# New orders of the engines' steps in a kernel of two mixtures of experts around a state-space mixer

**Profiler page.** The page is one execution under the profiler, slowest core; times in us unless marked ns, Lnnn a source line. Parts: engine busy times, 40 slices in busy tenths (PEclk is TensorE's granted clock), DMA queues, the critical chain, the costliest instruction groups (busy, mean ns, idle before and its releaser), DMA issues.

```text
span 517.6 us, 5949 instructions
## 1 busy us (share of the span) xinstructions
PE 480.1 (93%) x1705; PEld 292.6 (57%) x1705; DVE 363.4 (70%) x606; ACT 337.1 (65%) x532; POOL 306.2 (59%) x250
## 2 busy tenths in 40 slices
PE   2999999999999899999999979847999999999996
PEld 1666666466665466656456645324566666666563
DVE  2343134289999798999999999899998999531111
ACT  3454346986769976688986757756766666444432
POOL 2222020079993789996879977565999987330000
PEclk9999999999999799999999999979999999999999
DMA  7840030458996987689896578959888999007000
GB/s 229 228 155 2 0 124 0 136 196 236 268 232 118 242 233 221 180 173 259 193 248 257 136 162 174 225 126 245 194 219 222 260 257 188 0 0 225 0 0 23
DMA packets 33085, 85.23 MB, mean 165 GB/s; under 512 B 4134, under 2 KB 12764, under 8 KB 33052
## 3 DMA queue, kind: packets, MB, share of 16 engines
q1 hardware_dynamic: 25564, 57.58, 35.0%
q0 software_dynamic: 7488, 27.27, 28.3%
HBM read 56.13 MB, written 1.44 MB: 111 GB/s over the span
## 4 chain that ended last, share of the span: by engine, by line
PE 62%; issue 9%; DVE 9%; DMA 7%; POOL 6%; ACT 5%; DVEq 0%; POOLq 0%; ACTq 0%
PE ye_ps L559 30%; PE z_ps L548 25%; DMA y_odd<-read 4%; DVE d_ps L738 3%; DMA u<-read 3%; POOL inject L375 2%; DVE read L751 2%; PE yt_ps L573 2%; ACT d_ps L498 1%; DVE gexp L687 1%; ACT hid L437 1%; POOL u L393 1%; PE side_ps L527 1%; PE side_ps L596 1%; PE side_ps L515 1%
## 5 line engine op out<-in xcount | busy, mean ns | idle before, releaser
L559 PE MATMUL ye_ps<-hid,w 128*128 128x512 f32 x512 | 263.7, 597 | 1.1 <-DVE y_part L703 1.1
L437 ACT ACTIVATE hid<-z_ps,vec_cols 128x512 f32<-128x512 f32 x256 | 171.3, 682 | 99.6 <-PE z_ps L548 98.5
L548 PE MATMUL z_ps<-f_xhi,w_hi 128*128 128x512 f32 x256 | 180.2, 704 | 9.4 <-ACT hid L437 8.7
L375 POOL TENSOR_TENSOR inject<-dtu,b_bc 128x1024 f32<-128x1024 f32 x64 | 164.6, 2678 | 18.1 <-DVE dtu L733 11.9
L738 DVE TENSOR_TENSOR_SCAN d_ps<-d_ps,inject 128x512 f32<-128x512 f32 x128 | 153.4, 1220 | 12.6 <-ACT d_ps L498 8.8
L498 ACT ACTIVATE d_ps<-xpad,a_neg 128x512 f32<-128x512 f32 x128 | 86.9, 688 | 45.8 <-DVE read L751 42.2
L559 PEld LDWEIGHTS ye_ps<-hid,w 128*128 128x128 f32 x512 | 97.0, 190 | 25.1 <-ACT hid L437 1.5
L548 PE MATMUL z_ps<-f_xhi,w_lo 128*128 128x512 f32 x256 | 102.6, 401 | 0.0
L548 PE MATMUL z_ps<-f_xlo,w_hi 128*128 128x512 f32 x256 | 102.2, 399 | 0.1
L703 DVE SCALAR_TENSOR_TENSOR y_part<-ye_ps,vec_cols,mask_bc 128x512 f32<-128x512 f32 x64 | 47.1, 740 | 68.5 <-PE ye_ps L559 59.1
L360 POOL TENSOR_TENSOR y_part<-y_part 128x512 f32<-128x512 f32 x30 | 44.0, 1497 | 79.0 <-DVE y_part L703 78.9
(11 more groups left out here) (103 smaller groups left out, 342.8 us busy)
## 6 DMA issues: line engine op xcount, KB each, us to landing
mask_bc<-mask_dram SPq DMA_DIRECT2D x32, 512.0 KB, 6.8
b_bc<-bc_dram SPq DMA_DIRECT2D x32, 512.0 KB, 5.3
c_bc<-bc_dram SPq DMA_DIRECT2D x32, 512.0 KB, 6.1
u<-read POOLq DMA_DIRECT2D x28, 512.0 KB, 6.3
y_odd<-read POOLq DMA_DIRECT2D x24, 512.0 KB, 6.4
w<-in_L_ffn_W_dram SPq DMA_DIRECT2D x4, 512.0 KB, 7.1
b_bc<-in_L_ffn_W_dram SPq DMA_DIRECT2D x6, 256.0 KB, 6.1
xres<-in_L_attn_x_dram SPq DMA_DIRECT2D x4, 256.0 KB, 5.5
```

The source lines that it names most:

```text
L375: nc.gpsimd.tensor_tensor(inject[:, n % NINJ, :, :], dtu[:, m % 2, :, :], bcast, ALU.mult).then_inc(m_inject, 1)
L437: nc.scalar.activation(hid[:, n % NHB, :], z_ps[n % 2][:, :], ACT.Relu, bias=vec_cols[:, i:i + 1]).then_inc(f_relu, 1)
L548: mm = nc.tensor.matmul(z_ps[n % 2][:, :], w[:, i // HT, cols], v[:, g % 2, :], start=(k == 0), stop=(k == 2))
L559: nc.tensor.matmul(ye_ps[e % 2][:, :], w2[:, e % E, ht, :], hid[:, v % NHB, :], start=(ht == 0), stop=(ht == HT - 1)).then_inc(f_down, 1)
```

**Timings so far.**

- time, median of 3 (lowest to highest): 517.68 us (516.47 to 519.38)
- the profiled execution: its time, its span: 519.45 us, 517.6 us
- TensorE busy: 480.1 us, 93%
- VectorE busy: 363.4 us, 70%
- ScalarE busy: 337.1 us, 65%
- GpSimd busy: 306.2 us, 59%
- TensorE busy in 52 us from 208 / 260 / 312 / 364 us: 50.78 / 47.41 / 37.89 / 51.42 us
- VectorE busy in the same: 49.05 / 48.89 / 48.77 / 48.29 us
- the chain that ended last, by engine: TensorE 62%, issue 9%, VectorE 9%, DMA 7%, GpSimd 6%, ScalarE 5%

**Reference program.**

```python
x = x + 0.5 * ffn(layernorm(x))
x = x + mixer(layernorm(x))
x = x + 0.5 * ffn(layernorm(x))

# ffn
gate = x @ W_gate                                  # 8 experts
mask = softmax(where(gate >= second_largest, gate, -inf))
h = relu(einsum('bsd,edh->bseh', x, W1) + b1)      # H = 512
y = einsum('bseh,ehd->bsed', h, W2) + b2
return mean over e of (y * mask)

# mixer
xb, z = split(x @ in_proj_w)                       # 256 channels each
xb = silu(causal_depthwise_conv(xb, conv_w, conv_b))
dt = softplus(proj[:8] @ dt_proj_w + dt_proj_b);  b, c = proj[8:24], proj[24:40]   # proj = xb @ x_proj_w
state_t = exp(dt_t * a) * state + dt_t * b_t * u_t;  y_t = sum over 16 states of state_t * c_t
return ((y + D * xb) * silu(z)) @ out_proj_w
```

**Modification.** Only the five strings of `ORDER` are new. Each engine has the same steps as before, the same instructions, shapes and buffers; what differs is which step stands before which on its engine. The waits on semaphores follow from the letters and keep their rules.

```diff
--- before.py
+++ after.py
@@ -171,28 +171,28 @@
 
         ORDER = dict(
             sp="""
-                abbbbabbbcdeddebadedeebddbbdeecbeddaebbbeeedddedeebddacdeeebdbddbbeeddeeddeecdabedebedbbdeeddedaebde
-                bbbabbbfffbf""",
+                abbbbabbcbeedbddededabbeededdbbcddeeeedabddbbeeedddebaecbeddddebebbddeedeecddeabdebddebbeeddeedadebe
+                bbbafbbbbfff""",
             pool="""
-                aaagggbgcccgdcadcccddgcgcddcbdcgcdcdddcccgddccdfgdcegdccadcbddcccddcccggdddcdcdccgddccdgfdebcdcccddg
-                gcaddcccdddcccddccgdgdcdccdfcddcegdccaddccgddgcdcgcdcdcccddgcddgdfaggggg""",
+                aaggagbgacccdgccdcdccdcgdgdccbcddgcdddcccgddccdcfddecggcadccdbddccgdccgdddcdcccgdcddccgdcfddebcccddg
+                adccdccddgcdcdccdgcdgdcdccdgfcddcecdcgaddcccddcgcgddcdcgdcdccddgdfaggggg""",
             act="""
-                abaaacfffdffeffaaafbaffdffffffffgfffffffffffffeffbffffffhfijijffiikkllfdmffnnofoppffefsfrfffsrfqfrfs
-                fffrsffrfsrfffsrfffsrbffsrfffsffhrsffrffsfijsfijirfiskkllfdrmsffnrsnooppffreffsffrfsrfffsrffrqfsfffr
-                sfrfffbsffrshfffsdrfisrfjffrisjiffrsfifsfrfefkkllrmsffnsrfnofsofrppffrfsffrfsffrqsffrfffsfrhffsfirfs
-                ffjfsriffrjfisriffsbffrsfffsrkfkllrsffmrfdsnfrsnorofefsfrppsfrfsffrfsqffrsfffrsfffrsfrffsfrfsfffrsfb
-                frsfffrdsffesrffrffsffrsfffrsfffrsfffrsffrffsrfffsffffffffbfffdffeffffffffffffffffffffffffffff""",
+                aabcfaaaffdfeffffbffgfffdffffaaafffffeffffffffffffbfffffhijijfiiffkklfflmdnnoffoppfffrsffffrsqferffs
+                frffsfrffsrfsffbrsffffrsffrfffsrffhsriffsjifjsifrikfkllsmrffnsfrndoofsppffrfffrseffrffsfrsffqrsffrsf
+                ffsfrffbfrfsffrsfhffsriffsjdfrfsijfrfifsirffkkllfresfmfsnrfsnforoppfsfrffrsfffrqsffsfffrsfrfffrfshsf
+                fijfrsfirfffsrjisfffrfsfirffbrffskkllrfmsfrndrsnfsooerffsppffrsffffsfrfrfsffqsfrfsfffsrfsfrfffrsfrff
+                sbffrffrdsfferffsrfsfffrsfffrfsfrfsffrfsffrsffrffsffffffffbffdfffeffffffffffffffffffffffffffff""",
             pe="""
-                baeceeeedeeeaeeceeeeeeeeefeeeeedeefeeeeeeeefafeeeeegeehhcehheeiejjeedefeeeeeeeeeeeeefaeeeeeeefefeeee
-                eegeeeeheehehheceiejjeeffdeeeeeeeeeeefeekfeeeeeaeecegeeeheheeeheeheeefdeeiefjejeeeefeeeeeeeefeeeekeg
-                eeheeeeheehefeheaeeeeeceeeifeejjeedeeeffeeeeeeeeeeeeeeekfeeeeeaeeecefeedfeeeeeefeeeeeeeeeeeeeefeefee
-                eekeeeeaefeceeedeeefeeeeeeeeeeeeeeeeeffeeeeeeeeeeff""",
+                abeeceeedeeeaeeceeeeedeeeeeeffeeeeeeeeeeeeefafeeeegeehchhheeeeifjjeeedeeeeeeeeeeaeeeeeefeeeeeeeffeee
+                eeegeheeheheheceijejeeeffdeeeeeeeeeeeeekefefeeeaeeeeceegeeheheeefheeheeefeedijejeeeeeeeeefefeeeeeeke
+                egeeheheeeheeehfeeeeaeefeceeijjeedfeefeeeeeeeeeeeeeeeeekefeeefeeaeeeceeedeefeefeeeeeeeeefeeeeeeeeeee
+                efkeeeeaefeceedeeefeeeeeeefeeeeeeeeeeeeeeeeeefeeeff""",
             dve="""
-                bacdaaaebcfdebafffaaafffhfgicfjkdkkkkkefblmffnpqopnoqfnpoqfnopqnopqnfopfqnopnqogpinqfcpoqfnopjqnpqok
-                pfkqkkkkndopqnopqnfopelmfnqofpqnopnqopnoqffnpoqrbgnopnqifcopnqdpoqjffpqnopnoqfnpoqnpqokekkkkknopfqnp
-                qopnqofpfnqolmnpqofnopqnpoqgfinfpqorbjnpofqnpoqfkknopnqofpnqkkopqnpqcofknkopqdnpoqfnpoqenopqnopfqnlo
-                pnqmpoqgfnpfoqnopqnpofqnofpqnporqbnofpqnpocqnfpodqenpqoffnopnqopgqnpofqnfopqnpoqfnpoqnfopqnfopqtsfrb
-                cfdfegffffffffg""")
+                bacaadebcfaafdeffaafbfaffhgicjfdkkkkkfkeblmffpnoqnopfqnopqnopnqfopqnpoqfcnfopqnogpiqfnofpnqjopqnfpoq
+                kkpkkkqkndofpqnopqnopelmnofqfnpoqnopqnopqffnopqrpqbgfnopnoicfqnopqdpnqjopnqfopqnfopnqokfkkkkknpoeqnp
+                qofpqnopqnoflmpnoqfnpoqnopqgfpqinofpnqrobpqjnpokfnqofpkkqnopqnpfoqnokfpnqokcnokdpqfnopnoqepqnfopqnpo
+                qlmnpgqfofpnoqnpoqpfqnpqofpqnornobpfqnopqnofcpnofdqenpoqfnopqngpoqfnpofqnpoqnpofqnpofqnpoqnfopqtsfrb
+                fcdefgffffffffg""")
 
 
         def steps(engine):
```

**Forecast.** TensorE was taken to set the pace overall, the mixer's path through VectorE, GpSimd and adding DMAs from 260 to 364 us. Half of 10.4 us of holds counted: 517.7 less about 5 gives 512.5 us, between 504 and 520.5.

**Outcome.** Change in run time: +1.9%.

| | before | new orders |
|---|---|---|
| time, median (lowest to highest) | 518.53 us (516.47 to 519.55) | 529.51 us (526.88 to 531.90) |
| ratio, 95% interval | | 1.0194 (1.0144 to 1.0243) |
| the profiled execution: its time, its span | 519.45 us, 517.6 us | 531.90 us, 530.1 us |
| TensorE busy / not busy | 480.1 / 37.5 us | 489.9 / 40.2 us |
| mean granted clock of TensorE | 0.987 | 0.974 |

The kernel became 1.9% slower, 11 us. The work is the same, 1705 matrix products among it, and yet TensorE is busy 10 us longer. About 7 us of that are the lower granted clock (an estimate: 0.026 of 530 us lost where it was 0.013 of 518).

What follows compares the result with a forecast made beforehand.

Steps and rivals of the forecast that it cites:

- the forecast gain: Mixer's path: of up to 10.4 us of holds, half counted as coming back, 517.7 less about 5 us.
- What bounds the kernel where the change acts: From 260 to 364 us: mixer's path through VectorE, GpSimd and adding DMAs rules; TensorE idles about 19 us.
- What ends a hold: Taps and routing product on VectorE: worst cases read as held until GpSimd's row has a break, at 303.0 and 341.8 us.
- The price of a hold: Old orders, a tap and the routing product: 5.3 and 5.1 us above their medians, 10.4 together; both in full give 507.
- that a new order made for breaks removes holds: VectorE against GpSimd's row: a new order that meets breaks removes up to 10.4 us.
- The strongest way to the other side: Two other taps or routing products under GpSimd products, 5 us each, plus buffer waits: about 522 us; slower had chance 0.22.
- a wait or two: Across the new order: the many moved steps add waits for buffers, unsized by themselves, within the 522 us case.

**Why the prediction was wrong: the holds moved instead of going, and the order has a price of its own.**

A VectorE instruction with two operands in SBUF that meets GpSimd at work is held here: it lasts until GpSimd's row of products has a break, a stretch in which GpSimd stands still. The main cause of the 11 us is that the new orders do not take VectorE's instructions out of GpSimd's way. Three of them are still held, for 13.3 us over their medians where it was 13.2, so that the forecast gain did not come; and they are held in places that cost more: with waits that make a break for these three, the new orders took 518.1 us instead of 529.5. The second cause is an adding step of GpSimd that the new order puts too late, for some 4 us. By the medians, with a wait on GpSimd for each held instruction (three in the old orders, five in the new, where two more instructions were held once the first three were not):

| | us | difference |
|---|---|---|
| old orders | 518.5 | |
| old orders, breaks made for the held instructions | 510.6 | -7.9 |
| new orders | 529.5 | |
| new orders, breaks made for the held instructions | 516.2 | -13.3 |
| the same, with one adding step of GpSimd ahead of an inject and a pair | 512.4 | -3.8 |

So the 11.0 us between the two orders are 5.4 for holds (13.3 less 7.9), 3.8 for that step, and 1.8 for the rest. The medians come from several comparisons, in which the old orders took 517.9 to 519.7 us. Set against the old orders of its own comparison, each step gives 3.9 us for holds (12.7 less 8.8), 5.6 for that step and 1.5 for the rest. So each part is good to about 2 us, and which of the first two is the larger is not shown. What the waits themselves cost is inside these numbers.

- **What bounds the kernel where the change acts** (the mixer's path through VectorE, GpSimd and the adding DMAs, with TensorE waiting): right. A break for one held convolution tap alone brought the new kernel from 529.5 to 524.2 us, and its granted TensorE clock in the profiled execution from 0.974 to 0.990.
- **What ends a hold** (VectorE waits until GpSimd's row has a break): right. The tap with the longest hold started at 331.8 us, while GpSimd ran a pair (the sum of two experts) that ended at 332.7; it did not go then, but waited through two injects (products of dtu with b), the second of which ended at 338.2. The Trainium skill, SBUF — State Buffer, section "Who interferes with whom", says that a VectorE instruction with two SBUF inputs contends with a GpSimd instruction that reads SBUF, and that the order of issue decides which of the two blocks; the trace agrees, with a tap of 0.75 us that took 6.96. In its section "Summary: rules for kernel authors" the Trainium skill, SBUF — State Buffer, lets the second block until the first finishes. Here the tap outlasted the pair that ran when it came, by two injects that followed without a gap, and the measurement decides.
- **The price of a hold** (10.4 us for two in the old orders, 507 us if both went in full, half of it forecast): about right. Waits that make GpSimd stand still for them and for a third took the old orders to 510.6 us. The third held instruction, dt with 2.8 us over its median, was overlooked.
- **The step that failed: that a new order made for breaks removes holds.** The prediction asked how much of the 10.4 us would come back, and its sum has the held instructions meet breaks without a row that says they do. In the trace three instructions come 0.1, 1.3 and 0.1 us behind the end of a break, and are then held through the whole next row of GpSimd's products (2.9, 6.2 and 4.2 us over their medians). Nothing in an order says when a break comes: the first two of these breaks ended when an adding DMA landed, which no string fixes, and for the third the profile names nothing. With the tap of the 6.2 us moved five steps ahead in VectorE's string, into the 3.3 us for which GpSimd waits, and nothing else changed, the kernel took 525.5 us; a wait that holds GpSimd back for it gave 524.2.
- **The strongest way to the other side** (two other taps or routing products under a run of GpSimd products and a wait or two for buffers, 522 us): this is what came, in kind, but it was sized 7 us too small. It took the new holds to cost what the old ones did, 5 us each. They cost more: taking away about 11 us of holds gave 13.3 us back in the new orders (12.7 against the old orders of the same comparison), and about 12 us of holds gave 7.9 (8.8) in the old ones. TensorE stops behind the new holds for 3.3, 4.6 and 2.7 us and then runs at half its clock for a part of what follows: in the 20 us behind the tap's hold the granted clock was 0.75 and 0.66, and around the other two 0.83 and 0.84 over 10 us. In the old orders TensorE had stops of 3.1 us behind the held tap and of 4.1 and 3.2 us at and after the held routing product, but from 240 to 420 us only one stretch of 10 us in which the clock was clearly lower (0.67). With the five waits the mean of the profiled execution goes from 0.974 to 0.983. That the clock makes the difference in price is argued from these rows and not shown by a run of its own.
- **The moved steps that are no holds** were in the prediction as "a wait or two". One was worth more: an adding step for the total of the odd states, behind three injects and a pair, was issued at 259.0 us in the new orders with the holds gone, where the old orders with the holds gone have it at 253.0, and the join of the two totals came 7.6 us later. Moved ahead of one inject and the pair, in the new orders with five waits, it brought 516.2 to 512.4 us; put back behind two injects and the pair, in the old orders with three waits, it took 510.6 to 513.8. In the traces the join moved by 2.7 and 1.6 us, an earlier or later start of the execution taken out. The intervals are wide (0.9812 to 0.9963 against 0.9788 to 0.9880), so that the second alone would not show it; the first, and the join in both traces, do. The last 1.8 us were not taken apart; in that kernel a routing step is still held for 1.8 us over its median, and the join stands right behind an inject of 2.4 us that the old order does not have there.

**What to carry to other kernels.**

An instruction that may be held by another engine's row is not made safe by placing it where a break should be: here 0.1 to 1.3 us decided, and the price was the whole next row. Where the break matters, make it, by a wait on the engine that holds; here three waits in the old orders gained 1.7%, while a new order of everything lost 1.9%. And when every engine's order is made anew for one conflict, follow the serial chains that run through it (here DMAs that add into one total): one step behind three injects and a pair cost 3 to 4 us, by medians about as much as a hold.

**What the runs showed of the hardware.**

- VectorE did not get its turn between two GpSimd instructions that follow each other without a gap: a product of 0.19 us took 4.37 us, through an inject of 2.65 and a pair of 1.56 us.
- An adding DMA of 512 KB landed in anything from about 5 us (issued at 259.7 in the old orders with that step put back, the next one issued behind it at 265.0) to over 11 us (issued at 259.0 in the new orders with five waits, the next one at 270.7), with the DMA engines busy for 0.86 of the time from 259 to 270 us in the first case and all of it in the second. The place of such a step in the order is no measure of when its result is there.
- Executions can repeat closely, but need not. The old orders with three waits ran within 1 us of the old orders' trace up to the first hold, scan by scan, and went ahead by 5.3, 4.1 and 2.7 us at the three places where holds had been. The traces of the kernels made from the new orders, though, were 2 to 4 us ahead of the trace of the new orders before anything in them differed.
